# Last attention of a four-block kernel: one projection each for queries and keys, with the rotation's sine products written across the partition halves

## What was changed

The weights of queries and of keys are each laid out once over the 128 partitions: even features in partitions 0 to 63, odd ones in 64 to 127. One matmul makes each, so `pe_heads` runs twice a batch, not four times. VectorE multiplies this one result by the cosines in one instruction over 128 partitions, and by the sines in two of 64 partitions, each of which reads one half of the partitions and writes the other half. GpSimd's sum, and all behind it, is as before. With this go new slots: VectorE does the products at slots 2 and 3 and at 28 and 29 (before: 2 and 5, 22 and 28), the fold of the second half moves from slot 3 to 6, and ScalarE's two fold DMAs, and its parts of the keys, move by two or three slots; its first part of the queries stays at slot 8.

```diff
@@ -1467,8 +1467,8 @@
 
         def sb(name, shape, dt=F32):
             return ctx.enter_context(k.nc.sbuf_tensor(name, shape, dt))
-        self.WA, self.WV = sb("h_wa", [128, 4, 128]), sb("h_wv", [128, 128])
-        self.cb, self.BV = sb("h_cb", [128, 4]), sb("h_bv", [128, 128])
+        self.WA, self.WV = sb("h_wa", [128, 2, 128]), sb("h_wv", [128, 128])
+        self.cb, self.BV = sb("h_cb", [128, 2]), sb("h_bv", [128, 128])
         self.RC, self.RT = sb("h_rc", [128, 2, T]), sb("h_rt", [128, NT, 2, 4])
         self.QS, self.KS = [sb("h_qs0", [KR, H, T], BF16)], [sb("h_ks0", [KR, H, T], BF16)]
         self.rot, self.part = sb("h_rot", [128, 2, T]), sb("h_part", [128, 3, T], BF16)
@@ -1564,7 +1564,7 @@
 
     def g_heads(self, g, b, s):
         if b < NB:
-            g.wait_ge(self.rotated, 4 * b + 2 * s + 2)
+            g.wait_ge(self.rotated, 2 * b + s + 1)
             g.e.tensor_tensor(self.rot[:, 0, :], self.rot[:, 0, :], self.rot[:, 1, :], ALU.add).then_inc(self.added, 1)
 
     def g_first(self, g, b, s):
@@ -1676,9 +1676,10 @@
             self.g_values(g, b + 1)
             gate(b)
 
-    def pe_heads(self, pe, b, s, n, bank):
+    def pe_heads(self, pe, b, s, bank):
+
         if b < NB:
-            pe.e.matmul(self.k.ps[:, bank, :], self.WA[:, 2 * s + n, :], self.XT2[:, b, :],
+            pe.e.matmul(self.k.ps[:, bank, :], self.WA[:, s, :], self.XT2[:, b, :],
                         start=True, stop=True).then_inc(self.hm, 1)
 
     def pe_values(self, pe, b, bank):
...
@@ -1724,10 +1725,10 @@
             pe.wait_ge(*six[0])
             six[0] = (sem, value)
 
-        def heads(b, s, n):
+        def heads(b, s):
             if b < NB:
-                bank_six(self.rotated, 4 * b + 2 * s + n + 1)
-                self.pe_heads(pe, b, s, n, 6)
+                bank_six(self.rotated, 2 * b + s + 1)
+                self.pe_heads(pe, b, s, 6)
 
         def values(b):
             if b < NB:
@@ -1785,13 +1786,9 @@
 
         for u in range(self.FIRST, 64):
             if u == 12:
-                heads(1, 0, 0)
-            if u == 16:
-                heads(1, 0, 1)
+                heads(1, 0)
             if u == 28:
-                heads(1, 1, 0)
-            if u == 32:
-                heads(1, 1, 1)
+                heads(1, 1)
             if u == 36:
                 fold(0, 0)
             maximum(0, u)
@@ -1800,23 +1797,19 @@
             for slot in range(64 if b < NB else 24):
                 key, n, j = slot // 8, slot // 4 % 2, slot % 4
                 if slot == 2:
-                    heads(b + 2, 0, 0)
-                if slot == 3:
+                    heads(b + 2, 0)
+                if slot == 6:
                     fold(b, 1)
-                if slot == 5:
-                    heads(b + 2, 0, 1)
                 if slot == 10 and b:
                     divide(b - 1, 3)
                 if slot == 21 and b:
                     flip_back(b - 1)
-                if slot == 22:
-                    heads(b + 2, 1, 0)
                 if slot == 23 and b:
                     project(b - 1)
                 if slot == 26:
                     divide(b, 0)
                 if slot == 28:
-                    heads(b + 2, 1, 1)
+                    heads(b + 2, 1)
                 if slot == 35:
                     fold(b + 1, 0)
                 if slot == 36:
@@ -1893,13 +1886,13 @@
         for b in range(NB + 1):
             for slot in range(64 if b < NB else 24):
                 key, n, j = slot // 8, slot // 4 % 2, slot % 4
-                if slot == 9:
+                if slot == 12:
                     fold_out(b, 1)
-                if slot == 16:
+                if slot == 18:
                     fold_back(b, 1)
-                if slot == 41:
+                if slot == 44:
                     fold_out(b + 1, 0)
-                if slot == 48:
+                if slot == 50:
                     fold_back(b + 1, 0)
                 if slot == 8:
                     first_part(b + 2, 0)
@@ -1909,9 +1902,9 @@
                     a.wait_ge(self.back, b)
                     a.wait_ge(self.oe_read, 5 * (b - 1) + 4)
                     a.e.copy(self.OE[:, :], ps[:, 6, :]).then_inc(self.oc, 1)
-                if slot == 31:
+                if slot == 33:
                     first_part(b + 2, 1)
-                if slot == 34:
+                if slot == 36:
                     other_parts(b + 2, 1)
                 if slot == 46:
                     a.wait_ge(self.fin_in[b % 2], 32 * (b // 2 + 1))
@@ -1923,11 +1916,18 @@
                     gathered((8 * b + key - 1) // 8, (8 * b + key - 1) % 8 // 2)
 
     def v_heads(self, v, b, s, n, bank):
+
         if b < NB:
-            v.wait_ge(self.hm, 4 * b + 2 * s + n + 1)
+            v.wait_ge(self.hm, 2 * b + s + 1)
             v.wait_ge(self.rested, 2 * b + s)
-            v.e.scalar_tensor_tensor(self.rot[:, n, :], self.k.ps[:, bank, :], self.cb[:, 2 * s + n:2 * s + n + 1],
-                                     self.RC[:, n, :], ALU.add, ALU.mult).then_inc(self.rotated, 1)
+            if n == 0:
+                v.e.scalar_tensor_tensor(self.rot[:, 0, :], self.k.ps[:, bank, :], self.cb[:, s:s + 1],
+                                         self.RC[:, 0, :], ALU.add, ALU.mult)
+            else:
+                for (r, _), (to, _) in (HALVES, HALVES[::-1]):
+                    ins = v.e.scalar_tensor_tensor(self.rot[to, 1, :], self.k.ps[r, bank, :], self.cb[r, s:s + 1],
+                                                   self.RC[r, 1, :], ALU.add, ALU.mult)
+                ins.then_inc(self.rotated, 1)
 
     def v_values(self, v, b, bank):
         if b < NB:
@@ -2012,18 +2012,18 @@
                 if slot == 2:
                     heads(b + 2, 0, 0)
                 if slot == 3:
+                    heads(b + 2, 0, 1)
+                if slot == 6:
                     fold(b, 1)
-                if slot == 5:
-                    heads(b + 2, 0, 1)
                 if slot == 10 and b:
                     divide(b - 1, 3)
-                if slot == 22:
-                    heads(b + 2, 1, 0)
                 if slot == 23 and b:
                     project(b - 1)
                 if slot == 26:
                     divide(b, 0)
                 if slot == 28:
+                    heads(b + 2, 1, 0)
+                if slot == 29:
                     heads(b + 2, 1, 1)
                 if slot == 35:
                     fold(b + 1, 0)
@@ -2233,8 +2233,8 @@
         "rope_t": np.ascontiguousarray(np.stack([c4, s4], 1)),
         "ones": np.ones((3, 16 * 512), f).astype(b16),
         "none": np.zeros((3, 16 * 512), f).astype(b16),
-        "rope_c": np.ascontiguousarray(np.stack([np.repeat(np.concatenate([c4, s4], 1), 16, 1).T,
-                                                 np.repeat(np.concatenate([-s4, c4], 1), 16, 1).T])),
+        "rope_c": np.ascontiguousarray(np.stack([np.repeat(np.concatenate([c4, c4], 1), 16, 1).T,
+                                                 np.repeat(np.concatenate([s4, -s4], 1), 16, 1).T])),
     }
 
 
@@ -2249,7 +2249,7 @@
     at = np.arange(256)
     order = 128 * (at // 8 % 2) + 8 * (at // 16) + at % 8
     lane = np.arange(128)
-    even = lane % 16 * 8 + 2 * (lane // 16 % 4)
+    pairs = lane % 16 * 8 + 2 * (lane // 16 % 4) + lane // 64
     wq, wk, bq, bk = (a[f"L1_attn_{n}"] for n in ("Wq", "Wk", "bq", "bk"))
     arrays = {
         "x": a["L0_attn_x"], "w_in": a["L0_attn_w_in"].T[:, order], "b_in": a["L0_attn_b_in"][order], "taps": taps[order],
@@ -2258,8 +2258,7 @@
         "wqkv": a["L0_ffn_wqkv"], "q_scale": a["L0_ffn_q_scale"], "k_scale": a["L0_ffn_k_scale"],
         "wo": a["L0_ffn_wo"], "ln_g": a["L0_ffn_ln_g"], "ln_b": a["L0_ffn_ln_b"],
         "w1": a["L0_ffn_w1"], "b1": a["L0_ffn_b1"], "w2": a["L0_ffn_w2"], "b2": a["L0_ffn_b2"],
-        "wqk": np.stack([wq[even].T, wq[even + 1].T, wk[even].T, wk[even + 1].T], 1),
-        "bqk": np.stack([bq[even], bq[even + 1], bk[even], bk[even + 1]], 1),
+        "wqk": np.stack([wq[pairs].T, wk[pairs].T], 1), "bqk": np.stack([bq[pairs], bk[pairs]], 1),
         "wvT": a["L1_attn_Wv"].T, "bv": a["L1_attn_bv"], "woT": a["L1_attn_Wo"].T, "bo": a["L1_attn_bo"],
         "gamma_x": a["L1_ffn_gamma_x"], "gamma_slot": a["L1_ffn_gamma_slot"],
         "slots": a["L1_ffn_slot_embeds"].reshape(512, 128), "e_w1": a["L1_ffn_w1"], "e_w2": a["L1_ffn_w2"],
```

More of the change, by code:

```diff
@@ L1700, in guest @@
         def guest(b, place):
-            if b == 14 and place < 4:
+            if b == 14 and place in (0, 2):
                 pe.wait_ge(self.w, 32 + 96)
@@ L1704, in guest @@
                 pe.wait_ge(experts.putx, NB)
-                pe.wait_ge(self.rotated, place)
-                self.pe_heads(pe, 0, place // 2, place % 2, 0)
+                pe.wait_ge(self.rotated, place // 2)
+                self.pe_heads(pe, 0, place // 2, 0)
             if (b, place) == (14, 5):
-                pe.wait_ge(self.rotated, 4)
```

(1 more changed line is left out.)

## The program it belongs to

```python
def apply_rope(x, rope):
    x1, x2 = (x[..., ::2], x[..., 1::2])
    cos = rope[..., ::2]
    sin = rope[..., 1::2]
    return jnp.concatenate([x1 * cos - x2 * sin, x1 * sin + x2 * cos], axis=-1)
...
q = apply_rope(proj(Wq, bq), rope)
k = apply_rope(proj(Wk, bk), rope)
v = apply_rope(proj(Wv, bv), rope)
scores = jnp.einsum('bhqd,bhkd->bhqk', q, k) / math.sqrt(hd)
probs = jax.nn.softmax(scores, axis=-1)
out = jnp.einsum('bhqk,bhkd->bhqd', probs, v)
out = apply_rope(out, -rope)
out = out.transpose(0, 2, 1, 3).reshape(B, N, DIM)
return out @ Wo.T + bo
...
x = x + s * g
```

## Baseline

| | before |
|---|---|
| median of 3 runs | 3038.85 us (3035.88 to 3041.78) |
| the profiled execution's own time | 3041.0 us |
| its span in the trace | 3039.2 us |
| TensorE matmul busy | 2796.1 us, 92% |
| VectorE busy | 2248.7 us, 74% |
| ScalarE busy | 1796.4 us, 59% |
| GpSimd busy | 1478.7 us, 49% |
| mean granted TensorE clock | 0.967 of full |

### One profiled run, no edit

One profiled execution on the slowest core, in us unless ns is written; L12 is line 12 of the kernel. 1 busy time (PEld: TensorE's weight loads), 2 busy tenths in 40 slices (PEclk: granted clock), 3 DMA queues, 4 the chain that ended last, 5 costly groups with the idle time before them and its releaser, 6 DMA issues.

```text
span 3039.2 us, 55793 instructions
## 1 busy us (share of the span) xinstructions
PE 2796.1 (92%) x20844; PEld 1517.6 (50%) x20844; DVE 2248.7 (74%) x4504; ACT 1796.4 (59%) x4751; POOL 1478.7 (49%) x1899
## 2 busy tenths in 40 slices
PE   5878999998997999998993999998999999999997
PEld 4745666665434666665441666665233333333332
DVE  6558989974768989895565666664888888888882
ACT  4326767765325767775333666653476776777776
POOL 4039989883328998995221111111334444344332
PEclk9989999999999999999996999999799999999999
DMA  6611111111000111111001111102424334334230
GB/s 155 170 62 26 26 38 26 38 26 27 21 7 13 38 26 34 30 26 38 1 1 55 52 42 35 36 18 74 134 80 118 107 91 118 91 108 117 76 86 16
DMA packets 165821, 173.55 MB, mean 57 GB/s; under 512 B 22123, under 2 KB 153365, under 8 KB 161045
## 3 DMA queue, kind: packets, MB, share of 16 engines
q1 hardware_dynamic: 156958, 162.66, 20.3%
q10 hardware_dynamic: 8592, 7.31, 0.8%
HBM read 85.27 MB, written 55.31 MB: 46 GB/s over the span
## 4 chain that ended last, share of the span: by engine, by line
PE 78%; DVE 8%; ACT 7%; issue 4%; POOL 3%; DMA 1%; ACTq 0%; POOLq 0%; SPq 0%; DVEq 0%
PE ps L1762 8%; PE ps L1752 7%; PE ps L104 7%; PE ps L1696 7%; PE ps L568 6%; PE ps L617 4%; PE ps L603 4%; PE ps L635 4%; PE ps L595 3%; PE ps L581 3%; PE ps L870 3%; PE ps L881 3%; PE ps L890 3%; PE ps L1114 2%; ACT l_pm L658 2%
## 5 line engine op out<-in xcount | busy, mean ns | idle before, releaser
L1945 DVE TENSOR_REDUCE h_mx<-ps 128x1 f32<-128x512 f32 x1024 | 648.3, 683 | 87.4 <-PE ps L1696 86.8
L1879 ACT ACTIVATE h_pt<-ps 128x512 f32<-128x512 f32 x1024 | 549.0, 601 | 204.3 <-PE ps L1752 202.6
L658 ACT ACTIVATE l_pm<-ps,l_nmx 128x128 f32<-128x128 f32 x1024 | 360.6, 377 | 204.8 <-DVE l_nmx L738 204.8
L1696 PE MATMUL ps<-h_ks,h_qs 75*128 75x512 bf16 x1024 | 397.8, 391 | 9.9 <-DVE h_mx L1945 4.7
L1752 PE MATMUL ps<-h_qs,h_ks 75*128 75x512 bf16 x1024 | 387.7, 383 | 2.8 <-ACT h_pt L1879 2.3
L543 POOL TENSOR_TENSOR l_t<-l_t 128x1024 f32<-128x1024 f32 x128 | 302.6, 2364 | 49.3 <-DVE l_t L729 49.2
L507 POOL TENSOR_TENSOR l_pm<-l_pm,l_rc 128x1024 f32<-128x1024 f32 x128 | 243.0, 1898 | 117.8 <-DVE l_rc L755 116.2
L568 PE MATMUL ps<-l_wq,R 128*128 128x512 f32 x512 | 248.9, 611 | 29.1 <-DVE l_t L729 29.0
L1762 PE MATMUL ps<-h_pt,h_va 128*32 128x512 f32 x2048 | 272.4, 604 | 0.0
L536 POOL TENSOR_TENSOR l_t<-l_t,l_inv 128x1024 f32<-128x1024 f32 x128 | 243.7, 1904 | 0.0
L1752 PEld LDWEIGHTS ps<-h_qs,h_ks 75*128 75x128 bf16 x1024 | 98.7, 98 | 283.8 <-ACT h_pt L1879 182.2
(11 more groups left out here) (215 smaller groups left out, 5771.9 us busy)
## 6 DMA issues: line engine op xcount, KB each, us to landing
qk_scratch<-h_part SPq DMA_DIRECT2D x96, 384.0 KB, 3.5
h_qs<-qk_scratch SPq DMA_DIRECT2D x16, 1152.0 KB
h_ks<-qk_scratch SPq DMA_DIRECT2D x16, 1152.0 KB
c_w<-in_taps SPq DMA_DIRECT2D x16, 1024.0 KB, 7.5
l_vs<-l_vt SPq DMA_DIRECT2D x32, 512.0 KB, 5.7
l_vs<-l_vt SPq DMA_DIRECT2D x32, 384.0 KB, 3.7
a_xin<-in_x SPq DMA_DIRECT2D x16, 256.0 KB, 5.9
s_scratch<-m_s ACTq DMA_DIRECT2D x16, 256.0 KB, 4.4
```

The costliest lines, as they stand in the source:

```text
L658: ins = a.e.activation(self.PM[:, k, w8, :], ps[:, 4 + half, 128 * (w8 % 4):128 * (w8 % 4) + 128], ACT.Exp, bias=self.nmx[:, k, w8:w8 + 1] ...
L1696: pe.e.matmul(self.k.ps[:, at % 3, :], self.QS[k][:, h, 128 * qt:128 * qt + 128], self.KS[k][:, h, :], start=True, stop=True).then_inc(sel ...
L1879: a.e.activation(self.PT[:, key % 2, j, n, :], ps[:, 3 + at % 3, :], ACT.Exp, scale=1.0 / math.sqrt(8.0)).then_inc(self.exp, 1)
L1945: v.e.tensor_reduce(self.mx[:, b % 2, u:u + 1], self.k.ps[:, at % 3, :], AX, ALU.max, negate=True).then_inc(self.maxed, 1)
```

## Expected

TensorE was taken to bound the last attention. About 1.8 us a batch over fourteen batches with projections made 25 us, and about 1.5 us for the first batch's maxima loop was counted too: 3014 us, range 2996 to 3033 us.

## Timing with the edit

New time over old: 1.031, so slower.

| | before | after |
|---|---|---|
| median (6 runs each) | 3037.99 us | 3133.44 us (3119.02 to 3145.45) |
| ratio to before | | 1.031, 95% interval 1.0291 to 1.0329 |
| profiled execution's own time | 3041.0 us | 3145.45 us |
| its span in the trace | 3039.2 us | 3143.7 us |
| mean granted TensorE clock | 0.967 | 0.945 |

The change makes the kernel 3.1% slower. The profiled execution after is the slowest of its six, 12 us above their median, so what is read from its trace by the batch is somewhat above the median case.

A forecast was written before the change was run, and what follows sets the result against it.

The forecast's parts named there:

- The bottleneck: Last attention: TensorE bounds it, its matmuls busy 54.02 of 55.08 us a batch; VectorE has 46.33 us, ScalarE 39.05 us.
- the sum a batch: Last attention: about 3.6 us gained, TensorE standing 1 to 2 us, leaving about 1.8 us a batch over fourteen batches: 25 us.
- two projections and their waits: Last attention, a batch: two projections go, about 2.2 us, and waits at slot 22 and the fold, 1.4 us; together about 3.6.
- VectorE's crossing in two instructions: VectorE gains one product per projection pair, two times 0.76 us a batch, near 47.9 us, still under TensorE's 51.5 us.
- the sum late at slot 8: GpSimd folds first, its sum comes about 2 us after ScalarE wants it at slot 8; TensorE stands 1 to 2 us.
- the loop of the first batch's maxima: This loop is VectorE's and gives about 1.5 us back.
- The other side: Queue of fold, sum and first part holds TensorE 4 us a batch, VectorE's bursts add: about 3046 us; slower 0.08.

## Afterwards

### Why the prediction was wrong

The prediction was 3014 us, faster, with 2996 to 3033 us as its range. The kernel takes 3133.44 us, 3.1% more than before.

**Main cause.** The slowdown comes from two waits which the new slots brought, and above all from the half clock that TensorE is granted behind most of them, not from the new projections. First, ScalarE's 24 KB transfer of the split maxima moved from slot 41 to 44, where it leaves within 0.05 us of SyncE's 1152 KB load of the keys. It then lands in 9.0 us and not in 1.4 us, ScalarE stands 4.0 us at slot 50, where it waits for the landing, and TensorE 2.7 us. Second, GpSimd splits the maxima ahead of the sum of the products, and the maxima now reach it only at slot 6; ScalarE, which wants the sum at slot 8, waits for it, and TensorE stands 1.6 us. Putting the transfer back to slot 41 gave 3082.95 us, putting ScalarE's first part at slot 11 gave 3085.11 us, and the two together 3036.97 us, which is 96 us less than the changed kernel and 0.1% below the kernel before (ratio 0.9987, 0.9978 to 0.9996). The kernel before with only the two DMA slots moved took 3105.43 us, 63 us more. An estimate of the clock's part comes from each execution's time and mean granted clock: the kernel before loses 3.3% of its time to the clock, 100 us, and the six executions of the changed kernel 153 to 176 us. What is left is 2966 to 2972 us in all six, against 2941 us before, so about two thirds of the slowdown is the clock, and so is the spread of the six from 3119 to 3145 us.

**The bottleneck, right.** TensorE did bound a batch, and two projections fewer did shorten it: with both waits repaired and VectorE's crossing taken out (one sine product in place, which leaves out the exchange of the partition halves and gives wrong queries and keys) the kernel took 3008.62 us, and a batch 52.86 us against 55.09.

**The step that failed: the sum a batch.** The runs give each term. The prediction had a gain of 3.6 us from the projections and their waits, and 1.8 us given back at slot 8, where ScalarE waits for the sum; it had nothing for the other two terms.

| term, us a batch (mean of 12) | predicted | measured |
|---|---|---|
| two projections and their waits | 3.6 less | 2.23 less (55.09 to 52.86) |
| VectorE's crossing in two instructions | 0 | 1.90 more (52.86 to 54.76) |
| the sum late at slot 8 | 1.8 more | 3.27 more (54.76 to 58.03) |
| the transfer behind the keys' load | 0 | 4.61 more (58.03 to 62.64) |
| together | 1.8 less | 7.55 more |

Twelve batches by 7.55 us are 91 us of the 104.5 us between the two traces. The last three measured terms come from kernels that differ by one edit each, in this order; in another order a term may be somewhat larger or smaller. The first is the kernel before against the one with both waits repaired and no crossing, so it holds the other moved slots as well. The last one is read from the slowest execution: between the two traces the transfer costs 61.9 us, between the medians 50.5 us, nearly 1 us a batch less. The first one holds a new wait of 0.85 us for GpSimd's rotation too, so no run shows the 3.6 us by itself. For the loop of the first batch's maxima the prediction had 1.5 us; behind that loop the changed kernel was 1.8 us ahead. Counted as a gain or as a loss, that term brings the prediction's sum to 3012 or 3015 us, not to the 3014 us stated; next to the miss this is small.

**The transfer, missed.** The diff shows both DMA slots moved by two or three, and the prediction gave them no term. The rows that warn of it were in the trace of the kernel before: the transfer left at 2417.03 us, the keys' load at 2417.86 us, and three slots of about 0.7 us are more than that 0.8 us. Over four kernels with the transfer at slot 44, the 29 transfers that left 0.02 to 0.06 us ahead of the load landed in 8.7 to 9.9 us, but for one in 6.0 us; the 13 that left 0.45 to 0.92 us behind it in 7.9 to 8.7 us; the 12 that left 0.10 to 0.51 us ahead in 1.4 to 2.0 us. With the way back moved to slot 56 and the transfer still late (9.4 us to landing), the kernel took 3082.88 us, the same as with the transfer at slot 41: the wait is what costs. The Trainium skill, "DMA: Bandwidth & Descriptors", section "Queues, rings and completion order", says that the queues of SyncE and ScalarE are served by the same 16 DMA engines, which take turns between them packet by packet, and that a transfer's completion signal lands only after every earlier write of that engine, across its queues. By that rule a small transfer that starts with a large one completes late; the 9.0 us agree with it, and so do the 1.4 to 2.0 us with a lead of 0.10 us or more. No run here tells the turns from the held-back signal.

**The sum late at slot 8, seen but too small.** The order of fold, sum and first part was read rightly, and TensorE's stand of 1 to 2 us was measured as 1.6 us. Left out was what follows: TensorE's granted clock goes from 1.00 to 0.51 for 3.3 us behind it; the same follows the stand at slot 50. These are the two levels of 2.4 and 1.2 GHz. With only the wait for the sum left to cost anything (the transfer's way back moved to slot 56), the same stand of 1.6 us was followed by no half clock in a batch of 55.47 us, by some 3.5 us of it in one of 57.06 us and by some 7 us in one of 58.71 us. So behind a stand of 1.6 us the clock costs up to 3.2 us more. The stand alone costs 0.7 us against the repaired kernel (54.76 us a batch at full clock), in which the new wait of 0.85 us has come in its place. Over 660 us of the changed kernel's steady part the mean granted clock fell from 1.00 to 0.92, about 5 us a batch (0.08 of 62.64 us), out of the 7.9 us that the two waits cost together. What decides whether the clock falls behind a stand, and for how long, stays open. The Trainium skill, "TensorE: Matmul & The Clock Gate", Part 1, gives the clock two states, 1.2 GHz idle and 2.4 GHz busy, and says that how busy the engine has been lately sets which; the 0.50 and 1.00 in the short stretches agree.

**VectorE, wrongly called free.** Half of the partitions do take as long as all: 750 ns for 64 partitions by 512 elements, 750 ns for 128, as assumed. (The Trainium skill, "Vector Engine (DVE) Microarchitecture Reference", section 3.8, says that an instruction of 33 to 64 partitions can write to either half and a wider one stays in place, which agrees with the two instructions that the exchange takes.) The prediction compared busy sums (VectorE's 47.9 us under TensorE's 51.5 us) and concluded that VectorE had room. But in slots 2 and 3 three products of 0.75 us come within 3 us, while VectorE has next to nothing to spare in the slots themselves: four slots take TensorE 2.83 us in the chain of the kernel before, 0.71 us each, and one block's maxima take VectorE 0.68 us. TensorE may run three blocks ahead, and that does not cover the burst: in the chain of the kernel with both waits repaired, every piece from 2432.6 to 2438.9 us is VectorE's. The prediction named this burst among the ways to a slower kernel, but its main sum had it at nothing; with the sines as one instruction the repaired kernel took 3008.62 us, with two 3036.97 us.

**The other side.** The strongest way to a slower kernel was put at 3046 us. It held the right queue and the right burst, but neither the transfer nor the clock.

### What to carry to other kernels

Where a kernel's order is fixed by slots, every slot number in a diff is part of the change: look up in the trace which large transfer leaves within a microsecond of each small one whose landing an engine waits for, and keep the small one ahead (a tenth of a microsecond was enough here) or the wait far behind. Price a stand of a busy TensorE by itself and by the stretch of half clock behind it, which here was the larger part and differed from batch to batch. Do not hold busy sums per batch against each other where work comes in a burst: hold the burst against the buffers and the rest per slot.

### What the runs showed of the hardware

- A 24 KB transfer on ScalarE's queue beside a 1152 KB load on SyncE's queue landed in 1.4 to 2.0 us when it left 0.10 to 0.51 us ahead of the load (12 transfers), in 8.7 to 9.9 us, once in 6.0 us, when it left 0.02 to 0.06 us ahead (29 transfers), and in 7.9 to 8.7 us when it left 0.45 to 0.92 us behind (13 transfers).
- Stands of TensorE of 1.6 us and 2.7 us in otherwise full stretches were followed, within about 1 us of the restart, by some 3.5 us at half of the clock in the batch shown and by up to 14 us in others. Behind the same stand of 1.6 us, batches of one kernel took 55.47, 57.06 or 58.71 us at mean clocks of 1.00, 0.97 and 0.94.
- VectorE read PSUM in 64 partitions and wrote the other 64 partitions of SBUF in 750 ns, the same as 128 partitions that stayed in place.
